# TensorE multiplies a zeroed tile in its idle stretches ahead of the first products of a CIN tower

### Which function is being tuned?

```
e = jnp.stack([tbl_f[ids[:, f]] for f in range(39)], axis=1)      # 1024 x 39 x 16
prev = e
for k in range(3):                                                # CIN, 128 maps each
    z = jnp.einsum('bmd,bhd->bdmh', e, prev).reshape(b, D, m * h)
    t = jnp.einsum('bdc,co->bdo', z, ws[k]) + bs[k]
    t = jnp.transpose(t, (0, 2, 1))
    t = t / jnp.sqrt(jnp.sum(t * t, axis=(-2, -1), keepdims=True))
    logit.append(t); prev = t
z = jnp.sum(jnp.concatenate(logit, axis=1), axis=-1)              # 1024 x 384
h = jnp.concatenate([z, dense_ctx], axis=1)
h = jnp.maximum(h @ W_top1 + b_top1, 0.0)
h = jnp.maximum(h @ W_top2 + b_top2, 0.0)
y = h @ W_top3
```

### Which lines change?

Three groups of fp32 matmuls of 128 x 128 by 128 columns, with the zeroed tile as both operands, enter TensorE's stream: 20 before the spreads, 8 between spreads and picks, and four times 10 between the picks and the first turn. Each group of the last four is followed by one wait: for the first embedding fields, then for two, three and four chunks of products (`NEEDS[0]` is 4). The results land in PSUM banks that later work starts afresh.

```
+            def idle_turns(count, bank):
+
+                for _ in range(count):
+                    nc.tensor.matmul(PS[bank][:, 0:128], ZERO[:], ZERO[:], start=True, stop=True)
+
+            pe.wait_ge(zero_ready, 2)
+            idle_turns(20, 0)
             pe.wait_ge(selw_in, 16)
             pe.wait_ge(low_ready, 1)
             for t in range(SMALL):
...
                 if k == 3:
                     ins.then_inc(spread, 1)
+            idle_turns(8, 0)
             for g, bank in enumerate(TBANKS):
                 pe.wait_ge(table_in[min(g, 4)], 16)
...
                 ins.then_inc(picked, 1)
 
             pe.wait_ge(const_in, 16)
+            for c in range(NEEDS[0]):
+                idle_turns(10, 7)
+                pe.wait_ge(z_made, c + 1) if c else pe.wait_ge(x_ready, 1)
             for n in range(NT * NBLK):
                 turn(n)
```

### What did one profiled run look like?

The page is one execution under the profiler, slowest core; times in us unless marked ns, Lnnn a source line. Parts: engine busy times, 40 slices in busy tenths (PEclk is TensorE's granted clock), DMA queues, the critical chain, the costliest instruction groups (busy, mean ns, idle before and its releaser), DMA issues.

```text
span 297.1 us, 4996 instructions; the slowest of 8 cores (292.1 to 297.2 us)
## 1 busy us (share of the span) xinstructions
PE 279.3 (94%) x1298; PEld 224.7 (76%) x1298; DVE 246.7 (83%) x799; ACT 223.6 (75%) x775; POOL 222.3 (75%) x214
## 2 busy tenths in 40 slices
PE   1838999999999999999999999989999999999996
PEld 1726666668878888888888888868888888888885
DVE  0499596379699699889889888999899899989982
ACT  1003587789879688988888888859988888888831
POOL 4658700038979989899998999859998999999930
PEclk9995999999999999999999999999999999999999
DMA  6510887050000000000000000000000000000000
GB/s 162 145 42 7 205 269 232 9 172 12 0 2 2 1 2 0 1 1 2 0 1 1 2 0 1 2 2 0 0 2 2 0 0 4 0 0 0 4 0 0
DMA packets 4190, 9.57 MB, mean 32 GB/s; under 512 B 1223, under 2 KB 1949, under 8 KB 4162
## 3 DMA queue, kind: packets, MB, share of 16 engines
q1 hardware_dynamic: 3266, 8.57, 9.5%
q0 software_dynamic: 608, 0.16, 0.7%
q10 hardware_dynamic: 288, 0.52, 0.6%
HBM read 9.25 MB, written 0.00 MB: 31 GB/s over the span
## 4 chain that ended last, share of the span: by engine, by line
PE 66%; DVE 4%; issue 0%; ACT 0%
PE bank L814 21%; PE bank L816 21%; PE bank L815 20%; DVE ARENA L656 2%; PE bank L856 1%; PE bank L844 1%; PE bank L787 1%; PE bank L781 1%; PE bank L854 1%; PE bank L881 1%; DVE rb L589 0%; PE bank L875 0%; DVE ARENA L635 0%; DVE ra L587 0%; DVE ARENA L624 0%
## 5 line engine op out<-in xcount | busy, mean ns | idle before, releaser
L300 POOL TENSOR_TENSOR ARENA<-ARENA 128x512 f32<-128x512 f32 x188 | 195.0, 1065 | 22.4 <-ACT ARENA L438 17.7
L438 ACT ACTIVATE ARENA<-bank,emb 128x128 f32<-128x128 f32 x636 | 180.0, 385 | 21.3 <-PE bank L816 18.1
L656 DVE SCALAR_TENSOR_TENSOR ARENA<-bank,emb,ARENA 128x128 f32<-128x128 f32 x518 | 149.7, 345 | 5.5 <-PE bank L816 2.8
L814 PE MATMUL bank<-WH,PH 128*128 128x512 f32 x320 | 125.9, 393 | 0.0
L816 PE MATMUL bank<-WH,PL 128*128 128x512 f32 x320 | 123.5, 386 | 0.0
L815 PE MATMUL bank<-WL,PH 128*128 128x512 f32 x320 | 122.9, 384 | 0.0
L814 PEld LDWEIGHTS bank<-WH,PH 128*128 128x128 f32 x320 | 60.1, 188 | 13.0 <-ACT ARENA L438 0.4
L816 PEld LDWEIGHTS bank<-WH,PL 128*128 128x128 f32 x320 | 60.1, 188 | 12.3
L815 PEld LDWEIGHTS bank<-WL,PH 128*128 128x128 f32 x320 | 60.2, 188 | 11.3 <-issue 0.2
L382 ACT COPY ARENA<-bank 112x512 f32<-112x512 f32 (+2 forms) x28 | 16.4, 587 | 26.7 <-PE bank L720 26.7
L283 POOL DMA_INDIRECT emb<-in_tbl,idx x19 | 23.3, 1227 | 11.8 <-issue 4.6
(11 more groups left out here) (86 smaller groups left out, 142.6 us busy)
## 6 DMA issues: line engine op xcount, KB each, us to landing
ARENA<-in_w SPq DMA_DIRECT2D x8, 624.0 KB, 5.5
ARENA<-in_wt SPq DMA_DIRECT2D x1, 768.0 KB
ARENA<-in_near ACTq DMA_DIRECT2D x2, 256.0 KB, 3.7
ARENA<-in_near SPq DMA_DIRECT2D x2, 256.0 KB
ARENA<-in_wt SPq DMA_DIRECT2D x1, 512.0 KB
ARENA<-in_w0a SPq DMA_DIRECT2D x1, 448.0 KB
ARENA<-in_w0b SPq DMA_DIRECT2D x1, 448.0 KB
ARENA<-in_near SPq DMA_DIRECT2D x1, 320.0 KB
```

The lines of the kernel that those rows point to most:

```text
L300: return nc.gpsimd.tensor_tensor(dst, one, two, ALU.add)
L438: ins = nc.scalar.activation(V[:, v % NV, O * i:O * i + O], U[place(g) % NRING][:, O * i:O * i + O], ACT.Copy, scale=X[:, m, u % D:u % D + 1])
L656: nc.vector.scalar_tensor_tensor(dst, U[place(g) % NRING][:, O * i:O * i + O], X[:, m, u % D:u % D + 1], ZERO[:] if fresh else accD[:, u % ...
L814: nc.tensor.matmul(dst, PH[:, k, d, :], WH[:, k, cols], start=True, stop=False)
```

### What were the times without the change?

| what | value |
|---|---|
| time, median of 3 | 299.61 us (299.23 to 319.72) |
| the profiled execution's own time | 299.02 us |
| its span, slowest core (core 7) | 297.2 us |
| spans of cores 0 to 7 | 292.1, 293.0, 292.3, 293.1, 295.7, 297.1, 294.4, 297.2 us |
| PE busy on core 7 | 279.3 us (94%) |
| ZERO set by VectorE on core 7 | from 0.88 us, for 0.17 us |
| granted TensorE clock, slices of 7.4 us | 9995 999... (tenths of full speed) |

### Did it help?

Slower: a run takes 1.7% more time than it did.

The kernel took 304.34 us (303.64 to 304.94) against 299.42 us before: a ratio of 1.0172, with a 95% interval of 1.0153 to 1.0191. It is slower by 4.9 us, inside the 2% band but outside the forecast range of 298.2 to 302.0. Some executions of every kernel here fall into a second, slower state (319.72 us once for the kernel before); the ratios in this document leave them out, the median times do not.

A forecast was written before the change was run, and what follows sets the result against it. TensorE was taken to bound the kernel from the first turn on. Its stream summed to 25 to 28 us, a first turn near 26 against break-even at 25.8, hence 300.0 us, 298.2 to 302.0 in 8 of 10 cases.

The forecast's parts named there:

- the zero matmuls in the last wait overrun it: Between picks and first turn: forty zero matmuls, 9 to 10 us in program order, overrun the wait they fill.
- the first real turn comes near 26 us on every core: Start of TensorE's turns: the first real turn comes near 26 us and not at 23.36, whatever VectorE does.
- a sum along TensorE's stream: From 1.1 us: 20 zero matmuls 6.7 to 8.2, spreads 1.2 to 2.3, 8 more 1.9, picks about 5.0, forty 9 to 10.
- picks of about 5.0 us: TensorE's picks, before the last forty zero matmuls: about 5.0 us instead of 7.32, a mix of both clock paces.
- a first turn at 25.8 us to be break-even: First turn at full clock: starting at 28.44 - 2.62 = 25.8 us neither gains nor loses.
- the prediction's case on the fast side: Clock rises within 4 us of the first zero matmul; first turn at 24.3, time 298.1 us; no separate chance given.
- a full clock gives back about 2.4 us at the first turns: First turns on core 7: at full clock the second contraction starts at 26.0 instead of 28.44.
- the cores come out nearly level: Whole kernel: core 0 had 5 us to spare against core 7, so cores nearly level, the slowest unchanged.
- the quicker die loses over 5 us: Core 0, whose products were there at 19.41 us: the change costs it over 5 us.

### Why was the prediction wrong?

**The main cause.** Forty zero matmuls stand in TensorE's program between the picks and the first turn, and TensorE has to run all of them, in 9.1 us, whatever VectorE has ready. On the slowest core the picks ended only at 21.4 us, so these forty held the first turn until 30.18 us although the products it needs were ready at 25.28. With forty cut to twelve, and all else of the change kept, the picks ended as late (21.5 us) and the kernel took 300.07 us: 4.3 of the 4.9 us lost were gone.

**That the zero matmuls in the last wait overrun it, because TensorE runs in program order: right.** The forty, two records each in the trace, took 9.10 us, as forecast (9 to 10).

**That the first real turn comes near 26 us on every core, "whatever VectorE does": wrong, and this step failed.** The time of the first turn was a sum along TensorE's stream, 25 to 28 us, and one term of it was picks of about 5.0 us. On die 0 the picks took 8.0 to 10.6 us, and everything behind them in TensorE's order moved by as much: first turn at 28.6 to 30.2, spans of 300.0 to 301.5 us. The slowest core sets the time. The prediction held a first turn at 25.8 us to be break-even; 30.18 is 4.4 us later, and the slowest core's span grew by 4.3. On die 1 this term was right (4.83 us), and the others came out near their low ends, so that the first turn came at 24.2 to 24.8, just under the sum. That is the prediction's case on the fast side, an early full clock and a first turn at 24.3 us, and the spans of 295.6 to 296.1 us fit it. The term was taken from a clock argument alone, and it left out that one die is held up between about 11 and 16 us. A hint of this stood in the profile before. VectorE on core 7 waits 1.98 us for "remote" between its compares:

```profile
13.45 0.75 DVE L492 TENSOR_SCALAR ARENA<-bank,CONST 128x512 f32<-128x512 f32 x1 [1.98 <-remote]
15.68 1.29 DVE L503 TENSOR_TENSOR ARENA<-bank,MASK 128x512 f32<-128x512 f32 x2 [1.48 <-PE bank L744]
```

It starts its first mask at 15.68, while core 0 starts it at 11.02.

**What the two parts cost alone and together.** The prediction summed them in one stream with one length of the picks. The forty alone gave 299.73 us (ratio 1.0006), the 28 zero matmuls ahead of the picks alone 301.41 us (1.0070), both together 304.34 us (1.0172), which is more than the two losses added. With the forty alone the picks end at 15.6 to 17.4 us and the forty just fill the wait until 24.4 to 26.2. With the 28 ahead the picks of one die end at 19.8 to 21.4 us, the wait behind them has shrunk, and the fixed 9.1 us no longer fit. The 28 speed up the picks of the die that is not held up, 4.83 us against 6.4 to 6.7 on the shorter die before. But this brought nothing at the end: with the 28 alone its first turns came at 19.8 to 20.6 us, against 19.4 to 20.5 before, because VectorE's products came last there. On the held-up die the picks got longer.

**That a full clock gives back about 2.4 us at the first turns: right in size.** From core 7 before to core 3 after, the first turn moved from 23.36 to 30.18, by 6.82 us, and the span grew from 297.2 to 301.5, by 4.3; the difference is 2.5 us. The twelve transposes took 1.47 us for 2.78. The Trainium skill, "TensorE: Matmul & The Clock Gate", section "What's actually happening", has the throttled clock as the default that activity releases, and these rows agree. With twelve zero matmuls and none ahead the kernel took 298.50 us (ratio 0.9975, 0.9959 to 0.9991), a gain of 0.7 us: on core 7 of the slower die the groups of three were enough to hold the clock, on cores 5 and 6 it was at 0.50 in their first turns.

**That the cores come out nearly level, and that the quicker die loses over 5 us: wrong with the change.** The dies lay 4.2 us apart in their medians (300.1 and 295.9), against 3.7 before, and the quicker one lost 3.2 us (292.7 before). With the forty alone the spans were level, 295.7 to 297.6 us.

**What stays open.** With GpSimd's eight early gathers held back, all eight cores had picks of 4.83 us, in one execution; so the gathers seem to be needed for the stall of TensorE and VectorE. With 28 zero matmuls ahead it costs the picks more. Seven 512-column matmuls in their place gave 302.72 us (ratio 1.0129, 1.0054 to 1.0205), in between. Through what path the gathers hold the engines up was not found. The die that is held up goes with the set of runs: the same kernel before had die 1 as the longer in one set and die 0 in another, on another chip; why is open too. Every time of the kernels with zero matmuls comes from an execution whose spans were recorded, so no run shows whether the stall is there without the recording.

### What carries over to other kernels?

Work that only keeps a clock up stands in program order like any other: size it for the core on which the wait is shortest, in small groups between the waits, and not for the average wait. Two fillers can cost more together than each alone, because the first shortens the wait that the second was sized for; so compare both dies stage by stage, as the time is the slowest core's. Before a filler is put ahead of a stage, look whether the stage was last on the path at all: here VectorE's products were, and the faster picks of one die brought nothing.

### What did the runs show of the hardware?

- The granted clock of the windows can read 1.00 while TensorE works at the slow pace. On core 7 before it read 1.00 from 5 to 20 us, yet the spreads took 2.31 us against 1.28 with the zero matmuls ahead. The picks took 6.36 to 7.75 us over the eight cores before, against 4.83 on the four cores of die 1 with the change. The Trainium skill, "TensorE: Matmul & The Clock Gate", section "Seeing it yourself", warns that the clock's trace events have been unreliable on trn2; this case agrees for the spreads and at least a part of the picks.
- TensorE and VectorE of the four cores of one die were held up together between about 11 and 16 us, in steps of some 0.7 us (VectorE's waits on core 0 with the change: 0.70, 2.08 and 0.69 us). Two windows of core 3 with the change (busy and records of PE, PEld, DVE, ACT, POOL, then the granted clock, the DMA share and GB/s):

```profile
11.00:15.00 4.00, 1.66 (x8) 0.89 (x6) 0.75 (x1) 0.00 (x0) 2.13 (x3) 1.00 0.06 5
16.00:17.00 1.00, 1.00 (x6) 1.00 (x6) 1.00 (x2) 0.00 (x0) 0.00 (x0) 0.50 0.00 0
```

  PE is busy for 1.66 of 4 us, and the lull also costs the clock: it is at 0.50 when the picks come through. DMA moves 5 GB/s on core 3 because the weights of layer 0 are only loaded once the third compare is done, at 16.56 us on this core. On core 0, which was held up as well, DMA moved 196 GB/s from 11 to 15 us, so little or much traffic of its own is not what marks a held-up core.
- In every trace here one die lacks events. With the change 485 to 499 landings of DMA transfers were recorded per core on die 0, and 706 to 715 on die 1. Wherever one die was held up, it was the one with the fewer records. But with the gathers held back the records are fewer on die 0 as well (534 to 562 against 716 and 717), and no pick was late there, so the missing records alone don't make the stall.
